# Summing gathered rows: ScalarE's scalings and a VectorE reduction become multiply-adds on VectorE

**Profiler page.** The page is one execution under the profiler, slowest core; times in us unless marked ns, Lnnn a source line. Parts: engine busy times, 40 slices in busy tenths (PEclk is TensorE's granted clock), DMA queues, the critical chain, the costliest instruction groups (busy, mean ns, idle before and its releaser), DMA issues. The chain is left out here.

```text
span 6261.9 us, 56986 instructions
## 1 busy us (share of the span) xinstructions
PE 3202.4 (51%) x10896; PEld 2288.9 (37%) x10896; DVE 3460.5 (55%) x12104; ACT 2372.3 (38%) x7025; POOL 4528.0 (72%) x4624
## 2 busy tenths in 40 slices
PE   3113455566663345556664344556665334455557
PEld 1112233444442233344443233344444222334445
DVE  4654555655565556566656555566556555556332
ACT  1323333443443333344443333434444333344332
POOL 1777777777777777777777777777777777777750
PEclk9855555555555555555555555555555555555555
DMA  1212222223222212222321222222222222222220
GB/s 21 52 50 52 52 52 53 52 52 52 52 52 52 51 52 51 53 52 51 52 53 51 53 52 52 51 52 51 52 52 52 51 52 52 52 52 52 53 40 1
DMA packets 192720, 310.27 MB, mean 50 GB/s; under 512 B 117728, under 2 KB 118304, under 8 KB 192352
## 3 DMA queue, kind: packets, MB, share of 16 engines
q0 software_dynamic: 147584, 302.42, 20.4%
q1 hardware_dynamic: 39584, 2.87, 0.4%
q10 hardware_dynamic: 5184, 1.18, 0.1%
HBM read 304.98 MB, written 1.18 MB: 49 GB/s over the span
## 5 line engine op out<-in xcount | busy, mean ns | idle before, releaser
L453 POOL DMA_INDIRECT rows<-kv_table,row_i x4608 | 4521.3, 981 | 1531.3 <-issue 1317.9
L766 ACT ACTIVATE rows<-rows,row_w 128x128 f32<-128x128 f32 x4608 | 1396.3, 389 | 1838.1 <-ACTq L763 1838.0
L1007 DVE TENSOR_REDUCE kv<-rows 128x128 f32<-128x2048 f32 x288 | 1038.9, 3607 | 287.9 <-DVEq L1005 287.7
L503 PE MATMUL heads_ps<-vm,heads_probsT 128*128 128x64 f32 x2304 | 523.4, 407 | 971.1 <-PEq L501 964.2
L503 PEld LDWEIGHTS heads_ps<-vm,heads_probsT 128*128 128x128 f32 x2304 | 484.7, 313 | 1058.5 <-issue 1058.5
L477 PE MATMUL heads_ps<-kT,qmT 64*128 64x512 f32 (+3 forms) x960 | 685.4, 854 | 91.9 <-PEq L570 72.7
L879 DVE TENSOR_REDUCE heads_nmax<-heads_ps 128x1 f32<-128x256 f32 (+8 forms) x288 | 235.5, 818 | 381.4 <-DVEq L878 381.4
L687 ACT ACTIVATE heads_probsT<-heads_ps 128x512 f32<-128x512 f32 (+3 forms) x480 | 217.6, 482 | 550.5 <-ACTq L705 549.8
L477 PEld LDWEIGHTS heads_ps<-kT,qmT 64*128 64x128 f32 x960 | 259.9, 305 | 317.1 <-issue 290.4
L503 PE MATMUL select_ps<-v,select_probsT 128*128 128x64 f32 x1008 | 222.6, 410 | 270.7 <-PEq L497 270.7
L698 ACT ACTIVATE heads_probs<-heads_ps,heads_nmax 128x256 f32<-128x256 f32 (+8 forms) x288 | 227.6, 790 | 245.6 <-ACTq L697 243.7
(11 more groups left out here) (167 smaller groups left out, 5338.2 us busy)
## 6 DMA issues: line engine op xcount, KB each, us to landing
rows<-kv_table,row_i POOLq DMA_INDIRECT x4608
out<-outt ACTq DMA_DIRECT2D x36, 32.0 KB
patch<-x_in SPq DMA_DIRECT2D x64, 16.0 KB
w_s<-w SPq DMA_DIRECT2D x2, 256.0 KB, 4.1
posb<-pos SPq DMA_DIRECT2D x1, 256.0 KB, 3.0
b_s<-b SPq DMA_DIRECT2D x1, 256.0 KB, 4.3
keys_bd<-keysT SPq DMA_DIRECT2D x16, 8.0 KB, 1.7
wpk<-wq_pk SPq DMA_DIRECT2D x1, 128.0 KB, 3.2
```

Of the source, the lines that this page charges most:

```text
L453: pool.indirect_dma_start(out=rows[:, g % RING, r, :], out_offset=None, in_=kv_table, in_offset=bass.IndirectOffsetOnAxis(ap=row_i[:, i, g ...
L503: last = mm(t.M[:, 0:D], t.probsT[:, j * P:(j + 1) * P], v(j), start=(j == 0), stop=(j == n - 1))
L766: last = nc.scalar.activation(row, row, ACT.Copy, scale=row_w[:, i, g, r:r + 1])
L1007: step(V.tensor_reduce(kv[:, :, g, :], slot.rearrange("p r (w d) -> p w d r", w=2), AX.X, ALU.add))
```

**Old kernel.**

| what | value |
|---|---|
| time, median of 3 runs | 6262.58 us (6261.87 to 6263.69) |
| span of the profiled execution | 6261.9 us |
| GpSimd (POOL) busy | 4528.0 us, 72% |
| VectorE (DVE) busy | 3460.5 us, 55% |
| TensorE matmuls (PE) busy | 3202.4 us, 51% |
| ScalarE (ACT) busy | 2372.3 us, 38% |
| an undisturbed gather issue on GpSimd, line 453 | 0.94 us, 0.30 before the next |
| VectorE multiply of two SBUF inputs of 128x128 fp32, line 991 | 0.29 us |

**Reference program.**

```python
kv_scores, indices = _pk(x, Wq_pk, pk_keys)          # top 16 per head
ind = indices + offsets[None, None, :, None]
k = jnp.einsum('bnhk,bnhkd->bnhd', kv_scores, keys_table[ind])
v = jnp.einsum('bnhk,bnhkd->bnhd', kv_scores, values_table[ind])
sim = jnp.einsum('bihd,bjhd->bhij', q, k)            # then a causal softmax
out = jnp.einsum('bhij,bjhd->bhid', attn, v)
```

**Change tried.** The `gather` chain of ScalarE is gone. VectorE waits for the rows itself; row 0 and row 1 of a head are multiplied by their weights into two partial sums, the 14 others are multiplied and added, even rows to one sum and odd rows to the other, each after the last addition to the same sum, and one addition joins the two into the head's key and value. The wait for the weights is within VectorE now. VectorE's stages for a head stand two stages earlier in its order, one for each eight rows.

```diff
--- before.py
+++ after.py
@@ -245,6 +245,7 @@
         row_i = sb("row_i", [P, NT, HEADS // GROUPS, TOPK, GROUPS], U32)
         row_w = sb("row_w", [P, NT, HEADS, TOPK])
         rows = sb("rows", [P, RING, TOPK, 2 * D])
+        sums = sb("sums", [P, 2, 2 * D])
         kv = sb("kv", [P, 2, HEADS, D])
         kT = sb("kT", [P, 4, TOKENS])
         vm = sb("vm", [P, NT, HEADS * D])
@@ -330,11 +331,10 @@
         sims_seen = sem("sims_seen")
         fin_ready = sem("fin_ready")
         fin_exp = sem("fin_exp")
-        weights_ready = sem("weights_ready")
         rows_chosen = sem("rows_chosen")
         rows_landed = [sem(f"rows_landed{n}") for n in range(RING)]
         rows_seen = sem("rows_seen")
-        rows_scaled = sem("rows_scaled")
+        row_added = [sem(f"row_added{n}") for n in range(2)]
         slot_free = [sem(f"slot_free{n}") for n in range(RING)]
         kv_ready = sem("kv_ready")
         kv_free = sem("kv_free")
@@ -750,26 +750,6 @@
                 yield
                 yield
 
-            def gather(b, i):
-
-                act.wait_ge(weights_ready, 1)
-                act.sem_inc(weights_ready, -1)
-                for g in range(HEADS):
-
-                    use = (HEADS // RING) * i + g // RING + 1
-                    act.wait_ge(rows_landed[g % RING], b * (PER_USE * (HEADS // RING) * NT) + PER_USE * use)
-                    act.sem_inc(rows_seen, 1)
-                    act.wait_ge(rows_seen, 1)
-                    act.sem_inc(rows_seen, -1)
-                    for r in range(TOPK):
-                        row = rows[:, g % RING, r, :]
-                        last = nc.scalar.activation(row, row, ACT.Copy, scale=row_w[:, i, g, r:r + 1])
-                        if r == TOPK // 2 - 1:
-                            yield
-                    last.then_inc(rows_scaled, 1)
-                    yield
-                yield
-
             def heads(_b, i):
                 act.wait_ge(kq_ready, 1)
                 act.sem_inc(kq_ready, -1)
@@ -838,7 +818,7 @@
                 act.wait_ge(bq8_ready, 1)
                 act.sem_inc(bq8_ready, -1)
 
-            all_steps(act, loaded, front, select, gather, heads, tail)
+            all_steps(act, loaded, front, select, lambda _b, _i: None, heads, tail)
             act.wait_ge(out_stored, 16)
 
         @block.vector
@@ -988,29 +968,43 @@
                 dve.sem_inc(fin_exp, -1)
                 step(V.tensor_reduce(w_sum[:, 0, :], row_w[:, i, :, :], AX.X, ALU.add))
                 step(V.reciprocal(w_sum[:, 1, :], w_sum[:, 0, :]))
-                V.tensor_tensor(row_w[:, i, :, :], row_w[:, i, :, :],
-                                w_sum[:, 1, :].unsqueeze(2).broadcast_to([P, HEADS, TOPK]),
-                                ALU.mult).then_inc(weights_ready, 1)
+                step(V.tensor_tensor(row_w[:, i, :, :], row_w[:, i, :, :],
+                                     w_sum[:, 1, :].unsqueeze(2).broadcast_to([P, HEADS, TOPK]), ALU.mult))
                 yield
 
             def gather(b, i):
 
-                yield
-                yield
                 for g in range(HEADS):
                     if g == 0:
                         dve.wait_ge(kv_free, 1)
                         dve.sem_inc(kv_free, -1)
-                    dve.wait_ge(rows_scaled, 1)
-                    dve.sem_inc(rows_scaled, -1)
-                    slot = rows[:, g % RING, :, :]
-                    step(V.tensor_reduce(kv[:, :, g, :], slot.rearrange("p r (w d) -> p w d r", w=2), AX.X, ALU.add))
+                    use = (HEADS // RING) * i + g // RING + 1
+                    dve.wait_ge(rows_landed[g % RING], b * (PER_USE * (HEADS // RING) * NT) + PER_USE * use)
+                    dve.sem_inc(rows_seen, 1)
+                    dve.wait_ge(rows_seen, 1)
+                    dve.sem_inc(rows_seen, -1)
+                    for r in range(TOPK):
+                        total, row = sums[:, r % 2, :], rows[:, g % RING, r, :]
+                        w = row_w[:, i, g, r:r + 1]
+                        if r < 2:
+                            V.tensor_scalar(total, row, w, None, ALU.mult).then_inc(row_added[r % 2], 1)
+                        else:
+                            dve.wait_ge(row_added[r % 2], 1)
+                            dve.sem_inc(row_added[r % 2], -1)
+                            V.scalar_tensor_tensor(total, row, w, total, ALU.mult, ALU.add)\
+                             .then_inc(row_added[r % 2], 1)
+                        if r == TOPK // 2 - 1:
+                            yield
+                    for added in row_added:
+                        dve.wait_ge(added, 1)
+                        dve.sem_inc(added, -1)
+                    step(V.tensor_tensor(kv[:, :, g, :], sums[:, 0, :].rearrange("p (w d) -> p w d", w=2),
+                                         sums[:, 1, :].rearrange("p (w d) -> p w d", w=2), ALU.add))
                     dve.sem_inc(slot_free[g % RING], 1)
                     if g == HEADS - 1:
                         dve.sem_inc(kv_ready, 1)
                     yield
-                    if g < HEADS - 1:
-                        yield
+                yield
 
             def heads(b, i):
                 hs = h[:, b * NT + i, :]
```

**Forecast.** The prediction took GpSimd's row gathers to bound the kernel: 6262.6 us before, plus 110 for gathers waiting on two-input VectorE instructions, minus 4 at the last head, about 6368 us, range 6285 to 6470.

**After the run.** The kernel now needs 0.9% more time.

The changed kernel takes 6320.05 us in the median (6314.06 to 6322.18), against 6262.43 us before on the same chip: ratio 1.009, 95% interval 1.0075 to 1.0104. The profiled execution spans 6318.3 us, 56.4 more than before. The page after: part 1, and from part 5 (busy us, mean ns | idle before) the groups that answer to the earlier trace rows.

What follows compares the result with a forecast made beforehand.

Steps and rivals of the forecast that it cites:

- GpSimd sets the pace: GpSimd's 4608 row gathers, 4521.3 us, never stand still; the 1396.3 us leaving ScalarE and VectorE's reduce are off the path.
- Two-input instructions on VectorE hold up a gather that meets them: GpSimd gathers need something two-SBUF-input VectorE operations hold, 0.13 us after starting; about 17% of 4608, 800, wait.
- The wait of each: Each of 800 GpSimd gathers meeting VectorE's new multiply-adds waits some 0.14 us: 110 us more.
- A gather gets in between the instructions of a series: In a run of short two-input VectorE adds, a gather got in after the first ones, taking 1.17 us.
- the miss that the forecast named as its worst: VectorE multiply-adds so close that a gather waits for a whole half-head; no size or separate chance given.
- The last head saves 4 us: At the kernel's end, 16 scalings of roughly 0.3 us and a 3.6 us reduce against 4 to 5 us: about 4 us saved.
- VectorE was expected to end near 65% busy: VectorE, given the new multiply-adds, ends near 65% busy, which the four slots should hide.

**Why the prediction was right, and which term was too large.**

The main cause of the slower time: GpSimd's 4608 gather issues set the pace of the kernel, and the new multiply-adds, which read two SBUF inputs each, make the issues that meet them wait: 844 met one and lost 48.8 us. The issues sum to 4576.1 us after and 4521.3 before, and the span grew by 56.4 us. With a one-input copy in place of every multiply-add, and all else as in the changed kernel, the time fell back to 6257.41 us against 6261.29 for the kernel before (ratio 0.9993, interval 0.9983 to 1.0003). Plain two-input multiplications without a weight, added to the kernel before with a wait between them, cost the gathers 30.5 us, so two inputs are enough. How much of the multiply-add's hold is its weight isn't separated: with one input and the weight, 829 gathers lost 37.0 us.

- GpSimd sets the pace, and what ScalarE and VectorE lose or gain in busy time is worth nothing. Right. GpSimd's waits for slots and row numbers are 215.1 us after and 213.5 before. The kernel before without its scalings on ScalarE took 6270.22 us against 6269.78.
- Two-input instructions on VectorE hold up a gather that meets them. Right: 844 gathers met a multiply-add, where about 800 were forecast. The count agrees in part by luck, since the multiply-adds stand 0.263 us apart and not 0.22 as estimated, and only 586 of the 844 were late. Added to the kernel before, where they change nothing that is read later, 14 two-input multiplications a head cost 179 us.
- The wait of each, forecast at 0.14 us and 110 us in all. This is the term that was mis-sized: it measured 48.8 us over 844 gathers, 0.058 us each. The 0.14 us are half the record of 0.29 us of a two-input multiply, but a record is not the hold. The trace after shows a window of some 150 ns in every 263: a gather that begins outside it isn't late. With the multiply-adds on 64 of the 128 columns the loss fell to 10.6 us.
- A gather gets in between the instructions of a series. True of the change: none of the 844 gathers that met a multiply-add was late by more than about 0.2 us. But the short series that it was read from was not enough to say so in general, and that it held here was in part luck. The two-input multiplications added to the kernel before, back to back and 202 ns apart, kept 205 of 624 gathers waiting for 0.3 to 1.4 us, to the end of their series, the miss that the forecast named as its worst. With a wait for the instruction two places ahead, as the multiply-adds have it, none waited over 0.13 us, and the extra cost fell from 179 to 24.6 us.
- The last head saves 4 us. It did not reach the end. The last head's sums are ready 5.2 us earlier after the last gather (8.2 us instead of 13.4), but TensorE takes them up 18.2 us after it, as before (18.1): it is still in the attention of the tile before. From the last gather to the end the time is 197.0 us, and was 196.7.
- VectorE was expected to end near 65% busy. It ended at 59%, and the slots hid it as forecast.
- A part that was not in the sum: the gathers lost 7.9 us more than before to the old 16-bit multiplies and additions (211 gathers met one, 203 before) and 3.0 less to everything else. Why the issues fell so is not shown, and was not tried.

With 49.8 us for the new instructions, 4.9 for the old ones and 1.8 at the two ends, the sum is 56.5 us against the 56.4 of the spans and the 57.6 of the medians. The forecast of 106 us was nearly twice that, on the right side and with the right mechanism, but with a wait for each gather that was more than twice too long.

**What to carry to other kernels.**

When GpSimd's issue of indirect DMAs sets the pace, count a VectorE instruction by what it holds and not by its busy time: moving work from ScalarE to VectorE cost time here, with VectorE only 59% busy, because the new instructions, multiply-adds by a weight with two SBUF inputs, hold the issue. The reduction with one input of 2048 columns, 3.6 us a head, cost the gathers nothing; 3.7 us a head of multiply-adds cost them 49 us in all. One-input multiplications by a weight in their place still cost 37 us. Where two-input instructions can't be avoided there, a wait for the one two places ahead between them was cheap insurance (24.6 us against 179 for the same multiplications); whether a series without such waits is dear is read from the longest gathers in the trace.

**What the runs showed of the hardware.**

- A gather issue waits for a two-input VectorE instruction 0.13 us after its start, and then needs 0.81 to 0.82 us more. The wait under a multiply-add of 128 columns falls from 142 ns to 0 as the gather starts from 75 to 220 ns behind the instruction's start. The gather that began first is held too: eight began 0.10 to 0.11 us ahead of a 16-bit two-input multiply of 1.8 us and took 2.74 to 2.75 us.
- In a series of 14 plain two-input multiplications 202 ns apart, with no wait between them, the gathers that began within 22 ns ahead of one (339 of them) were 0.5 us late on average and up to 1.38 us. The long waits of these, 203 of over 0.3 us, all began ahead of the eighth instruction or a later one, and none of the 35 at the first seven was long. Why this one point of the period is so bad, and only in the second half, stays open.
- A multiplication by a weight with one SBUF input, 128 columns in fp32, holds the gather as well (37.0 us over 829 gathers) and is itself held: 525 of 4032 took over 450 ns, at 0.50 to 0.54 us after a gather's start. A reduction over one element with the same shape holds nothing. The Trainium skill, "SBUF — State Buffer", section "Who interferes with whom", counts tensor_scalar among the instructions that can take both of VectorE's port pairs, and tensor_reduce on trn2 among those that never contend; by that rule, the two runs agree. The same section tells of a probe in which tensor_tensor did not stall DMAs, and infers that descriptor generation needs the write side; for these indirect gathers the measurement decides otherwise, with 180.5 us lost under the added tensor_tensor instructions.
